# Attention's products of probabilities with values: key tiles 0 and 1 in one place of a group, in place of two

### What is the reference?

```python
scores = jnp.einsum('bhqd,bhkd->bhqk', q, k) / jnp.sqrt(jnp.float32(dh))
causal = jnp.triu(jnp.ones((T, T), dtype=bool), k=1)
scores = jnp.where(causal[None, None], jnp.float32(-1000000000.0), scores)
attn = jax.nn.softmax(scores, axis=-1)
out = jnp.einsum('bhqk,bhkd->bhqd', attn, v)
out = out.transpose(0, 2, 1, 3).reshape(B, T, D)
return out @ wo
```

### What does the change do?

The products with key tile 1 move up: they now follow those of key tile 0 directly, behind the first head's scores, and no longer stand behind the second head's scores. Tiles 2 and 3 stay where they were.

```diff
@@ -1293,14 +1293,13 @@
             scores(s, 0, 0)
             max_chunk(s + 2, 1)
             scores(s, 0, 1)
-            values(s - 1, (0,))
+            values(s - 1, (0, 1))
             max_chunk(s + 2, 2)
             scores(s, 1, 0)
             if done is not None:
                 turn_att(done)
             max_chunk(s + 2, 3)
             scores(s, 1, 1)
-            values(s - 1, (1,))
             turn_max(s + 1)
             max_chunk(s + 2, 4)
             scores(s, 2, 0)
```

### Where does the old version spend its time?

How to read it: one execution, slowest core, us unless ns; L and a number is a source line. 1 busy time by engine, 2 the same in 40 slices (tenths; PEclk the granted TensorE clock), 3 DMA queues, 4 the chain that set the end, 5 groups by cost and what they waited for, 6 DMA issues and landing times.

```text
span 573.2 us, 8045 instructions
## 1 busy us (share of the span) xinstructions
PE 518.4 (90%) x2712; PEld 233.8 (41%) x2712; DVE 464.6 (81%) x661; ACT 338.3 (59%) x495; POOL 310.1 (54%) x336
## 2 busy tenths in 40 slices
PE   2999867999999999999999989959979999999995
PEld 1533222333333333333333224535555656656553
DVE  6397488999999999999999996846878778777731
ACT  2439869766666737666576511621136776767773
POOL 2000045999799997989799994545761122111110
PEclk9999669999999999999999999989999999999999
DMA  8321691553634446253433119358333223233100
GB/s 253 134 65 70 208 343 67 174 166 122 201 127 147 148 157 209 70 182 117 164 111 110 58 35 192 88 132 198 111 113 86 67 65 99 55 87 79 29 23 18
DMA packets 46974, 69.93 MB, mean 122 GB/s; under 512 B 5579, under 2 KB 23987, under 8 KB 46355
## 3 DMA queue, kind: packets, MB, share of 16 engines
q1 hardware_dynamic: 46774, 69.33, 39.9%
q0 software_dynamic: 160, 0.10, 0.1%
HBM read 57.09 MB, written 11.93 MB: 120 GB/s over the span
## 4 chain that ended last, share of the span: by engine, by line
PE 52%; DVE 18%; issue 12%; ACT 11%; POOL 3%; DMA 2%; SPq 1%; DVEq 0%; POOLq 0%; ACTq 0%
PE bank L591 7%; PE bank L1187 6%; PE bank L602 6%; PE bank L615 6%; PE bank L1170 6%; PE bank L1127 5%; DVE bank L771 5%; DVE rowmax L1495 3%; PE bank L579 3%; PE bank L630 3%; PE bank L1102 2%; ACT dA L683 1%; DVE h L781 1%; ACT probs L1362 1%; PE bank L1062 1%
## 5 line engine op out<-in xcount | busy, mean ns | idle before, releaser
L801 POOL TENSOR_TENSOR hC<-h,c_rep 128x1024 f32<-128x1024 f32 x64 | 151.0, 2359 | 95.8 <-DVE h L781 93.5
L781 DVE TENSOR_TENSOR_SCAN h<-dA,bank 128x1024 f32<-128x1024 f32 x64 | 146.2, 2285 | 2.2 <-ACT dA L683 0.2
L1495 DVE TENSOR_REDUCE rowmax<-bank 128x1 f32<-128x384 f32 (+3 forms) x176 | 104.5, 635 | 32.0 <-PE bank L1127 31.5
L683 ACT ACTIVATE dA<-delta_rep,A 128x512 f32<-128x512 f32 (+1 forms) x128 | 81.8, 710 | 24.8 <-DVE h L781 24.6
L807 POOL TENSOR_TENSOR ffn_rows<-ffn_rows,w_rep 128x512 f32<-128x512 f32 x64 | 81.1, 1268 | 3.5 <-PE bank L615 3.5
L771 DVE TENSOR_TENSOR bank<-du_rep,bank 128x1024 f32<-128x1024 f32 x64 | 78.2, 1222 | 2.8 <-PE bank L579 2.8
L591 PE MATMUL bank<-xnP,gate_g 128*128 128x512 f32 x128 | 71.5, 643 | 9.6 <-ACT silu_g L693 9.4
L1362 ACT ACTIVATE probs<-bank 128x896 f32<-128x896 f32 x64 | 59.0, 921 | 35.9 <-PE bank L1170 34.8
L693 ACT ACTIVATE silu_g<-bank 128x512 f32<-128x512 f32 x68 | 38.8, 596 | 64.7 <-PE bank L591 64.5
L602 PE MATMUL bank<-xnP,gate_v 128*128 128x512 f32 x128 | 68.9, 621 | 3.5 <-DVE ffn_rows L759 1.7
L615 PE MATMUL bank<-ffn_rows,down 128*128 128x512 f32 x128 | 68.7, 618 | 0.0
(11 more groups left out here) (172 smaller groups left out, 741.0 us busy)
## 6 DMA issues: line engine op xcount, KB each, us to landing
w_rep<-comb_dram SPq DMA_DIRECT2D x64, 256.0 KB, 3.2
delta_rep<-delta_dram SPq DMA_DIRECT2D x32, 256.0 KB, 4.0
du_rep<-du_dram SPq DMA_DIRECT2D x32, 256.0 KB, 3.6
c_rep<-c_dram SPq DMA_DIRECT2D x16, 256.0 KB, 3.5
q_rows<-q_stack SPq DMA_DIRECT2D x32, 96.0 KB
k_rows<-k_stack SPq DMA_DIRECT2D x32, 96.0 KB
q_free<-q_stack SPq DMA_DIRECT2D x32, 96.0 KB
q_stack<-qk_parts SPq DMA_DIRECT2D x4, 384.0 KB, 2.5
```

The source lines that it names most:

```text
L683: ins = nc.scalar.activation(dA[:, n % A_SLOTS, g, g:], delta_rep[:, r % REP_SLOTS, g, g:], ACT.Exp, scale=scale)
L781: nc.vector.tensor_tensor_scan(row(h[:, n % 2]), row(dA[:, n % A_SLOTS]), row(bank[:, DBU:DBU + 2, :]), 0.0, ALU.mult, ALU.add).then_inc(s ...
L801: nc.gpsimd.tensor_tensor(hC[:, n % C_SLOTS], h[:, n % 2], c_rep[:, q, :].unsqueeze(1).to_broadcast([P, 2, SEQ]), ALU.mult).then_inc(hC_do ...
L1495: nc.vector.reduce_max(rowmax[:, t % 2, i, heads[0]:heads[-1] + 1], src, AX_X).then_inc(max_done, 1)
```

### How fast was the old version?

| what | value |
|---|---|
| time, median of 3 | 575.69 us (575.33 to 578.29) |
| the profiled execution's own time | 575.01 us |
| its span in the profile | 573.2 us |
| busy over the span: TensorE, VectorE, ScalarE | 518.4, 464.6, 338.3 us |
| stretch 480 to 500 us: TensorE, VectorE, ScalarE | 19.61, 15.61, 15.45 us of 20 |
| stretch 540 to 560 us: TensorE, VectorE, ScalarE | 18.21, 7.33, 14.79 us of 20 |
| matmuls of the products with values | 512, from 433.5 to 564.9 us |

### What was predicted before the run?

TensorE's in-order stream was taken to bound the kernel; 4 us from thirteen groups and 0.5 us from each of two more were summed to about 4.5 us, giving 580 us, predicted as 579.8 us, range 573.5 to 583.5.

### Faster or slower?

The edit cost 1.3% of the run time.

With the change the kernel took 584.64 us (median of 4 runs, 584.17 to 585.49), beside 576.99 us for the kernel before (median of 4, 575.33 to 581.38). The ratio is 1.0126, with a 95% interval from 1.0086 to 1.0166; of 577 us that is 7.3 us more (5.0 to 9.6). The profiled execution's span is 582.4 us, after 573.2 us.

The account below looks back on a forecast made before the run.

Parts of the forecast that it names:

- TensorE's in-order stream sets the pace of a group, and two reductions close it: Attention groups of 8.33 us: TensorE is almost never idle, handing the chain over once, to two VectorE row-max reductions of 1.30 us.
- One place instead of two saves 0.14 us: Values batches of key tiles 0 and 1 in each group: joined they should take 1.63 us instead of 1.77.
- Head 2's scores wait for head 1's exponential: Inside a group: the exponential frees its banks at 489.55, while head 2's scores could start at 489.24, so TensorE stands.
- The wait passes through the copy of the maxima to head 3's scores, which is the group's 0.3 us: Later in a group: the copy ends at 490.52, head 3's scores wait until about 491.50, a delay of about 0.3 us.
- Thirteen groups give 4 us: Thirteen full attention groups, each delayed by about 0.3 us, together lose 4 us.
- The two last groups, without maximum chunks, give 0.5 us each: Two groups where ScalarE's work matters more: perhaps 0.5 us lost in each.

### Why was the prediction right in its direction and too small in its size?

The measured outcome is a kernel slower by 7.3 us (5.0 to 9.6). Its main cause: the products with key tile 1, some 0.65 us of TensorE's work, had stood between head 1's and head 2's scores, and covered the exponential whose end frees head 2's banks. Without them 0.17 + 0.17 + 0.32 + 0.27 = 0.93 us of work stand there (a maximum chunk, that is a piece of the products for the row maxima, then head 1's second-half scores, the turned maxima, another chunk) against a chain of 0.02 + 0.93 + 0.05 = 1.00 us through ScalarE: the exponential with the two short steps around it. TensorE pauses. That costs 0.07 us of missing work, and 0.17 us because head 2's first four matmuls add 0.56 us behind a pause where they added 0.39 us before; the group goes from 8.33 to 8.56 us. When maximum chunk 2 was moved into the same gap, with the merged batch kept, the group was back at 8.34 us; when tile 1 was moved down to tiles 2 and 3 instead of up, it was 8.56 us again; and when the merged batch was put behind head 1's scores, the wait appeared ahead of head 1, at 8.92 us a group. The move of chunk 2 alone left the kernel at 8.33 us a group and 577.15 us beside 577.57 us.

Step by step:

- *TensorE's in-order stream sets the pace of a group, and two reductions close it.* Right: the two reductions of 1.30 us are in the chain before and after.
- *One place instead of two saves 0.14 us.* Wrong, and it would have been wrong as the road to a faster kernel too. The batch alone shrinks by 0.13 us in the chain, but the piece behind the old place, the turned maxima, grows from 0.20 to 0.32 us. From start to start these take 0.32 us in both kernels; what stays is a step of 0.15 us behind head 1's scores, ahead of tile 1's products before and of the turned maxima after. The 0.14 us was read from two pieces of the chain (0.99 us for 512 columns, 0.78 us for 384), as if what is beside the columns belonged to the batch. In the timeline of before, tile 1 goes from its start at 488.22 to the next matmul's at 488.89, 0.67 us, and 384 columns at the rate of those two pieces (0.21 us for 128) are 0.63 us. With the wait gone the merged kernel took 8.34 us a group, so there is no saving.
- *Head 2's scores wait for head 1's exponential.* Right, and this is the main cause. I forecast their start from 489.38 to about 489.55, 0.17 us later, with a pause of 0.31 us (from 489.24). Counted from the start of the first values batch of the group, they start 3.43 us after it (490.83 to 494.26) where it was 3.21 us (486.17 to 489.38), 0.22 us later, and the pause is 0.25 us.
- *The wait passes through the copy of the maxima to head 3's scores, which is the group's 0.3 us.* Wrong. The copy ended 1.75 us after the start of head 1's exponential and not 1.89 us, since the 1.89 us of before held a wait for TensorE's turned maxima, which ended at 489.28, just ahead of the copy's start at 489.31, and not ScalarE's work alone. Head 3's scores started 0.22 us after head 2's exponential had ended. The group lost 0.23 us, all of it ahead of head 2's scores.
- *Thirteen groups give 4 us.* Near for a mixed reason: over thirteen periods, counted at the negation of the maxima on GpSimd, it is 116.23 us before (433.57 to 549.80) and 120.20 us after (436.52 to 556.72), 4.0 us more. Ten ordinary periods give 10 x 0.23 = 2.3 us. The three at a batch's end give 3 x 0.55 us, nearly double the 0.3 us that I gave every group: there the merged batch does delay a chain, since the copy of the finished attention follows head 1's exponentials on ScalarE.
- *The two last groups, without maximum chunks, give 0.5 us each.* Right in kind; they gave 0.64 us each, tile 1's whole time, which had run beside ScalarE.
- *Left out:* the last projection. Its eight matmuls added 2.09 us to the chain, 1.17 us before. The granted clock was 0.96 in the 5 us ahead of it and 0.50 (the level of 1.2 GHz) from its start on, where the kernel before had 1.00 until 570 us. That the change causes this is not shown (see the end).

Together these are 2.3 + 1.65 + 1.3 + 0.9 = 6.2 us, which is also what the two traces differ by from head 0's first scores on; it leaves 1.1 of the 7.3 us to the time ahead of them. The prediction's terms were 4 us for thirteen groups and 0.5 us for each of two more. They add up to 5 us, not to the 4.5 us that it wrote, and its 579.8 us is 4.1 us above the 575.69 us that it started from.

So these steps failed: the path of the wait, which does not pass through the copy of the maxima; the size at the batches' ends (0.55 us a group, not 0.3) and in the two last groups (0.64 us, not 0.5); and two terms that it put at nothing, the last projection (0.9 us) and whatever differs ahead of the attention loop. The steps inside the loop and the projection don't lead out of the range by themselves: 575.69 + 6.2 is 581.9 us, below its upper end of 583.5 us. The measured 584.6 us lies above it only with the part ahead of the loop, and the cause of that part stays open.

The remaining 3.0 us of the 9.2 us between the two profiled spans lie ahead of the loop, where the programs are the same. Four more kernels with that same program ahead of the loop came to it between 424.4 and 429.7 us, and the earliest of them had the merged batch. The kernel before alone took from 574.02 to 580.94 us in 19 later runs. So I take them for differences between executions; neither that nor a part of the change in them is shown.

The profile is read here with one rule of the Trainium skill. Head 2's four matmuls added 0.39 us before and 0.56 us behind the pause, 0.17 us more for the same work. The Trainium skill ("TensorE: Matmul & The Clock Gate", sections "Step-by-step: what each phase is for" and "Single matmul latency") says that a matmul's drain is hidden behind the next only back to back, and gives (398 + N) / 2.4 ns for one alone at 2.4 GHz. For 128 columns that is 219 ns, and the traces agree with a median of 219 ns; the starts lie 0.05 to 0.06 us apart when nothing is waited for. So a wait costs the exposed latency as well as its own length.

### What carries over to other kernels?

Work on an in-order engine that stands between a buffer's producer and its next user is cover for the engine that empties the buffer; before moving it, add up what is left in that gap and hold it against the whole handover, here 0.93 us against 1.00 us. Count a saving from merging two batches only after adding the pieces behind each place, since the time that a place seems to cost may be charged to the next one. And look at the groups that differ, the ends of batches and the last ones, by themselves: here they held 3.0 of the 5.3 us that the order of work cost (6.2 us without the projection's 0.9).

### What did the runs show of the hardware that was not expected?

TensorE's clock at the end of the kernel is not the same from kernel to kernel. The windows of the kernel after and of the change with chunk 2 moved, each with the 5 us ahead of the last projection and the time from its start on (start:end us, its length, busy times of TensorE, its weight loads, VectorE, ScalarE and GpSimd, granted clock, DMA):

```profile
571.81:576.81 5.00, 2.95 (x36) 1.63 (x29) 0.55 (x2) 1.17 (x2) 0.00 (x0) 0.96 0.02 3
576.81:582.00 5.19, 2.07 (x8) 1.78 (x8) 0.69 (x1) 0.00 (x0) 0.00 (x0) 0.50 0.18 51
```

```profile
570.76:575.76 5.00, 2.95 (x36) 1.62 (x28) 0.55 (x2) 1.17 (x2) 0.00 (x0) 1.00 0.00 0
575.76:580.00 4.24, 1.16 (x8) 0.97 (x8) 0.69 (x1) 0.00 (x0) 0.00 (x0) 1.00 0.21 62
```

The first fell to the lower level just ahead of the last projection. So did the kernel with tile 1 joined to tiles 2 and 3 and the one with the merged batch behind head 1's scores; in all three the granted clock was 0.50 from the projection's start on, and the projection added 2.09 us. The second kept the higher level, and its projection added 1.17 us. It added as much in the kernel before and with chunk 2 moved alone. In these two the granted clock fell as well, but behind the projection: it was 0.94 from 570 to 573 us in the kernel before, and 0.65 from 571.33 to 574 us with chunk 2 moved alone. The work ahead of the projection was the same in both windows above, 2.95 us of TensorE in 5 us, so it doesn't explain which level a kernel meets. What decides it was not tried, and each kernel has one trace. From these traces the 0.9 us at the very end can't be credited to the order of work.
